# A two-stage transformer kernel: 24-row layout transfers, score matmuls over 96 and 128 rows, second-stage weights in four portions

**Profiler page.** How to read it: one execution, slowest core, us unless ns; L and a number is a source line. 1 busy time by engine, 2 the same in 40 slices (tenths; PEclk the granted TensorE clock), 3 DMA queues, 4 the chain that set the end, 5 groups by cost and what they waited for, 6 DMA issues and landing times.

```text
span 357.7 us, 7074 instructions; the slowest of 8 cores (348.4 to 357.7 us)
## 1 busy us (share of the span) xinstructions
PE 290.2 (81%) x2456; PEld 175.6 (49%) x2456; DVE 235.5 (66%) x855; ACT 220.3 (62%) x435; POOL 181.3 (51%) x203
## 2 busy tenths in 40 slices
PE   5852749985998787996598898998999989979765
PEld 2330215332344133354565576666765766658554
DVE  2692948675457675556777768577675777775443
ACT  1150017553446387783377987978969789687722
POOL 5500003238123349993468687667866796670000
PEclk9695555898559899999699999999999999999999
DMA  6135562653020000011010011101110111111201
GB/s 164 32 102 128 163 227 80 177 158 103 8 56 11 4 0 1 2 32 31 0 36 21 20 33 32 36 6 35 32 34 6 36 32 34 27 26 35 50 5 30
DMA packets 15325, 18.30 MB, mean 51 GB/s; under 512 B 5153, under 2 KB 10926, under 8 KB 15290
## 3 DMA queue, kind: packets, MB, share of 16 engines
q1 hardware_dynamic: 15290, 17.86, 18.8%
HBM read 10.87 MB, written 2.10 MB: 36 GB/s over the span
## 4 chain that ended last, share of the span: by engine, by line
PE 38%; ACT 24%; DVE 12%; issue 9%; DMA 7%; POOL 6%; SPq 3%; ACTq 0%; DVEq 0%; POOLq 0%
ACT PX L1177 6%; PE ps L448 5%; PE ps L597 5%; PE ps L541 4%; PE ps L512 4%; PE ps L495 4%; PE ps L648 3%; DVE PX L921 3%; PE ps L710 3%; PE ps L612 3%; PE ps L632 2%; ACT L1089 2%; ACT G L1217 2%; ACT L1217 2%; DMA QA<-NMT 2%
## 5 line engine op out<-in xcount | busy, mean ns | idle before, releaser
L857 DVE CUSTOM_DVE_ANT_0 ps<-ps,causal 128x512 f32<-128x512 f32 (+3 forms) x128 | 59.6, 517 | 34.9 <-PE ps L495 34.6
L495 PE MATMUL ps<-KA,QA 72*128 72x512 bf16 (+3 forms) x128 | 42.4, 396 | 12.9 <-DMA KA<-parts 9.3
L512 PE MATMUL ps<-QA,KA 75*128 75x512 bf16 (+3 forms) x128 | 39.5, 360 | 13.2 <-DMA QA<-NMT 9.9
L1376 POOL TENSOR_TENSOR inv<-ss,nhalf 128x16 f32<-128x16 f32 x16 | 46.9, 2928 | 1.3
L1392 POOL TENSOR_TENSOR RS<-RAW,rot 128x512 f32<-128x512 f32 x32 | 44.0, 1380 | 1.0 <-ACT RAW L1167 0.9
L1177 ACT ACTIVATE PX<-PX,nm 128x128 f32<-128x128 f32 x128 | 39.2, 392 | 0.3 <-DVE nm L921 0.3
L1130 ACT ACTIVATE opened<-ps 128x512 f32<-128x512 f32 (+1 forms) x48 | 23.9, 532 | 22.8 <-PE ps L512 22.3
L1130 ACT ACTIVATE PT<-ps 128x512 f32<-128x512 f32 (+1 forms) x48 | 23.8, 533 | 20.4 <-PE ps L512 20.0
L495 PEld LDWEIGHTS ps<-KA,QA 72*128 72x128 bf16 x128 | 13.5, 115 | 41.8 <-DVE nmax L857 15.8
L921 DVE CUSTOM_DVE_ANT_0 PX<-ps,band 128x128 f32<-128x128 f32 x128 | 28.2, 284 | 5.4 <-PE ps L632 5.3
L597 PE MATMUL ps<-wqkv,ZT 128*128 128x512 f32 x64 | 30.9, 605 | 0.4 <-ACT ZT L1141 0.4
(11 more groups left out here) (141 smaller groups left out, 699.6 us busy)
## 6 DMA issues: line engine op xcount, KB each, us to landing
V_even<-V_odd SPq DMA_DIRECT2D x32, 130.0 KB, 2.3
QA<-parts SPq DMA_DIRECT2D x24, 96.0 KB
KA<-parts SPq DMA_DIRECT2D x24, 96.0 KB
parts<-opened SPq DMA_DIRECT2D x4, 384.0 KB, 8.1
wqkv<-in_wqkv SPq DMA_DIRECT2D x1, 1536.0 KB
rot<-in_rot SPq DMA_DIRECT2D x2, 512.0 KB
w<-in_w SPq DMA_DIRECT2D x2, 341.0 KB
X<-in_x SPq DMA_DIRECT2D x2, 256.0 KB, 5.2
```

Of the source, the lines that this page charges most:

```text
L495: last = pe.matmul(dst[:, c0:c0 + w], QA[e][0:QK_ROWS, h % UNIT, qt * P:(qt + 1) * P], KA[e][0:QK_ROWS, h % UNIT, 0:w], start=True, stop=True)
L512: last = pe.matmul(dst[:, c0:c0 + w], KA[e][0:ROWS, h % UNIT, kt * P:(kt + 1) * P], QA[e][0:ROWS, h % UNIT, kt * P:S], start=True, stop=True)
L857: ins = v.tensor_tensor_reduce(for_max(x)[:, c0:c0 + w], for_max(x)[:, c0:c0 + w], causal[:, S - w:S], -1.0, -NEG, ALU.add, ALU.min, nmax[ ...
L1376: g.tensor_tensor(inv[m % 2][:, :], ss[:, :], nhalf[:, :], ALU.pow).then_inc(inv_ready, 1)
```

**Old kernel.**

| what | value |
|---|---|
| time, median of 3 | 358.25 us (358.02 to 361.18) |
| the profiled execution, its time | 359.68 us |
| its span on the slowest core | 357.7 us |
| spans of the 8 cores | 348.4 to 357.7 us |
| mean granted TensorE clock by core | 0.895 to 0.917 |
| busy share: TensorE, VectorE, ScalarE, GpSimd | 81%, 66%, 62%, 51% |
| TensorE waits for DMA QA<-NMT, up to 140 us | 9.9 us |
| TensorE waits for DMA KA<-parts, up to 140 us | 9.3 us |

**Computes.**

```python
# x: (16, 512, 128) float32
def attn(x, wq, wk, wv, wo):            # 16 heads of 8, causal, rotary
    q, k, v = (split_heads(x @ w.T) for w in (wq, wk, wv))
    q, k = q * cos + rotate_half(q) * sin, k * cos + rotate_half(k) * sin
    scores = einsum('bhqd,bhkd->bhqk', q, k) / sqrt(8)
    p = softmax(where(causal_mask, min, scores))
    return merge_heads(p @ v) @ wo.T

def layer(x, ...):                      # run twice: 8 heads of 64, window 64
    q, k, v = split(shift_token(x) @ wqkv)
    q, k = rotary_xpos(l2norm(q) * qs, l2norm(k) * ks)
    x = x + local_attention(q, k, v) @ wo
    h = layernorm(shift_token(x)) * lg + lb
    a, g = split(h @ w1 + b1)
    return x + (a * gelu(g)) @ w2 + b2

x = x + attn(layernorm(x), ...)
x = x + layer(layer(layernorm(x), ...), ...)
```

**Patch.** The parts of k are stored to DRAM so that the three parts of an element are neighbouring rows. Each of the six layout transfers of a unit then has a source of 24 plain rows: k to 24 rows in a block, q to every third row. Before, each transfer of q had a source of 8 rows repeated three times. The maxima and the ones move from rows 72 to 74 to rows 96 to 98. The maximum scores are computed over rows 0 to 95 and the others over all 128 rows; rows without content are cleared once, by VectorE for QA and by ScalarE for KA, and the first layout waits for that. The weights of the second stage come in four portions: band, one rotary table and scales behind the maxima of unit 0, each layer's wqkv behind units 1 and 2, and all else behind unit 3. The tables are scaled as soon as the first portion is in; the unscaled table is loaded once and not twice. The definitions of the two new semaphores and two wait counts that follow from the above are left out.

```diff
 SPLIT = 3
 QK_ROWS = SPLIT * SPLIT * E1
-ROWS = QK_ROWS + SPLIT
+MAX_ROWS = 96
 SEG = {0: (0, 512), 1: (512, 384), 2: (1024, 256), 3: (896, 128)}
 CHUNKS = ((0,), (1, 3), (2,))
...
             "lx_tr", "lx_ready", "lgate_mm", "lup_mm", "lgelu", "lhid", "ldown_mm", "lz_out"))
         fin, y_out = sem("fin"), sem("y_out")
-        N_CONST = 5 + L * 9
+        N_CONST = 1 + L + 9
         N_MADE = LANES * 2 + 5
 
...
 
                 sp.wait_ge(parts[z], w + 1)
-                sp.dma_start(parts_dram[z][w].rearrange("(a p) (h s) -> (p h) a s", a=SPLIT, h=H1),
-                             qkp[z][:, w, :, :]).then_inc(stored[w][z], 16)
+                if w == 0:
+                    sp.dma_start(parts_dram[z][0].rearrange("(a p) (h s) -> (p h) a s", a=SPLIT, h=H1),
+                                 qkp[z][:, 0, :, :]).then_inc(stored[0][z], 16)
+                else:
+                    rows = parts_dram[z][1].rearrange("(p a) (h s) -> a p h s", a=SPLIT, h=H1)
+                    for a in range(SPLIT):
+                        sp.dma_start(rows[a], qkp[z][:, 1, a, :]).then_inc(stored[1][z], 16)
 
             def lay_out(u):
...
                 for w in range(2):
                     if h0 == 0:
-                        sp.wait_ge(stored[w][z], 16)
-                    for a in range(SPLIT):
-                        r0 = a * SPLIT * E1
+                        sp.wait_ge(stored[w][z], 16 * (1, SPLIT)[w])
+                    for o in range(SPLIT):
                         if w == 0:
-                            src = parts_dram[z][0, a * E1:(a + 1) * E1, cols]
-                            src = src.rearrange("(o p) c -> o p c", o=1).to_broadcast([SPLIT, E1, UNIT * S])
-                            dst = QA[e][r0:r0 + SPLIT * E1, :, :]
+                            dst = QA[e][o:QK_ROWS:SPLIT, :, :]
                         else:
-                            src = parts_dram[z][1][:, cols]
-                            dst = KA[e][r0:r0 + SPLIT * E1, :, :]
-                        sp.dma_start(dst, src).then_inc(laid[e], 16)
+                            dst = KA[e][o * SPLIT * E1:(o + 1) * SPLIT * E1, :, :]
+                        sp.dma_start(dst, parts_dram[z][w][:, cols]).then_inc(laid[e], 16)
 
             def lay_maxima(u):
...
                 sp.wait_ge(nmt_ready, u + 1)
                 for a in range(SPLIT):
-                    sp.dma_start(QA[e][QK_ROWS + a:QK_ROWS + a + 1, :, :],
+                    sp.dma_start(QA[e][MAX_ROWS + a:MAX_ROWS + a + 1, :, :],
                                  NMT[a * H1 + h0:a * H1 + h0 + UNIT, :]).then_inc(nm_laid[e], 16)
 
...
 
                 if u == 0:
-                    shared = ((band[:, :, :], t["band"]),
-                              (wqkv[:, :, :], t["wqkv"].rearrange("l d n -> d l n")),
-                              (lgb[:, :, :], t["lgb"]),
-                              (b1[:, :, :, :], t["b1"]),
-                              (G[TAIL:TAIL + 1, 2, :], t["one_row"]))
-                    for dst, src in shared:
+                    sp.dma_start(band[:, :, :], t["band"]).then_inc(consts, 16)
+                    sp.dma_start(rot[:, 0, :, :, :, :], t["rot"]).then_inc(rope2_in, 16)
+                    sp.dma_start(scl[:, :, :, :], t["scl"][:, 0:4:2, :].rearrange("(o l) n e -> o l n e", o=1)
+                                 .to_broadcast([P, L, 2, E2])).then_inc(rope2_in, 16)
+                elif u <= L:
+                    sp.dma_start(wqkv[:, u - 1, :], t["wqkv"][u - 1]).then_inc(consts, 16)
+                elif u == L + 1:
+                    w2_rows = t["w2"][:, 0:2 * P, :].rearrange("l (c p) n -> c p l n", p=P)
+                    for dst, src in ((wo2[:, :, :, :], t["wo2"].rearrange("l (j p) n -> p l j n", p=P)),
+                                     (lgb[:, :, :], t["lgb"]),
+                                     (b1[:, :, :, :], t["b1"]),
+                                     (G[TAIL:TAIL + 1, 2, :], t["one_row"]),
+                                     (w1[:, :, :], t["w1"].rearrange("l d n -> d l n")),
+                                     (w2[:, :, 0, :], w2_rows[0]),
+                                     (w2[:, :, 1, :], w2_rows[1]),
+                                     (w2[0:TAIL, :, 2, :], t["w2"][:, 2 * P:HID, :].rearrange("l p n -> p l n")),
+                                     (w2[TAIL:TAIL + 1, :, 2, :], t["b2"].rearrange("(o l) n -> o l n", o=1))):
                         sp.dma_start(dst, src).then_inc(consts, 16)
-                elif u <= L:
-                    l = u - 1
-                    sp.dma_start(rot[:, l, :, :, :, :], t["rot"]).then_inc(consts, 16)
-                    for n in range(2):
-                        sp.dma_start(scl[:, l, n, :],
-                                     t["scl"][l:l + 1, 2 * n, :].to_broadcast([P, E2])).then_inc(consts, 16)
-                    sp.dma_start(wo2[:, l, :, :], t["wo2"][l].rearrange("(j p) n -> p j n", p=P)).then_inc(consts, 16)
-                    sp.dma_start(w1[:, l, :], t["w1"][l]).then_inc(consts, 16)
-                    for c, (c0, w) in enumerate(CH):
-                        sp.dma_start(w2[0:w, l, c, :], t["w2"][l, c0:c0 + w, :]).then_inc(consts, 16)
-                    sp.dma_start(w2[TAIL:TAIL + 1, l, 2, :], t["b2"][l:l + 1, :]).then_inc(consts, 16)
 
             def shift_tokens(m):
...
             sp.dma_start(seen_t[:, :], t["seen_t"]).then_inc(masks_in, 16)
             sp.dma_start(identb[:, :], t["identb"]).then_inc(masks_in, 16)
-            for e in range(RING):
-                sp.dma_start(KA[e][QK_ROWS:ROWS, :, :], t["ones"]).then_inc(ones_in[e], 16)
             for w in range(2):
                 store(0, w)
+            sp.wait_ge(cleared, 2 * RING)
             for u in range(RING):
                 lay_out(u)
+            for e in range(RING):
+                sp.dma_start(KA[e][MAX_ROWS:MAX_ROWS + SPLIT, :, :], t["ones"]).then_inc(ones_in[e], 16)
             for w in range(2):
                 store(1, w)
...
                     qt = NT - 1 - r
                     c0, w = SEG[r][0] - base, SEG[r][1]
-                    last = pe.matmul(dst[:, c0:c0 + w], QA[e][0:QK_ROWS, h % UNIT, qt * P:(qt + 1) * P],
-                                     KA[e][0:QK_ROWS, h % UNIT, 0:w], start=True, stop=True)
+                    last = pe.matmul(dst[:, c0:c0 + w], QA[e][0:MAX_ROWS, h % UNIT, qt * P:(qt + 1) * P],
+                                     KA[e][0:MAX_ROWS, h % UNIT, 0:w], start=True, stop=True)
                 last.then_inc(scored, 1)
 
...
                 for kt in CHUNKS[c]:
                     c0, w = SEG[kt][0] - base, SEG[kt][1]
-                    last = pe.matmul(dst[:, c0:c0 + w], KA[e][0:ROWS, h % UNIT, kt * P:(kt + 1) * P],
-                              QA[e][0:ROWS, h % UNIT, kt * P:S], start=True, stop=True)
+                    last = pe.matmul(dst[:, c0:c0 + w], KA[e][:, h % UNIT, kt * P:(kt + 1) * P],
+                              QA[e][:, h % UNIT, kt * P:S], start=True, stop=True)
                 last.then_inc(scored_t, 1)
 
...
                 moments(z, in_stats, in_mean, in_var)
 
+            for e in range(RING):
+                v.memset(QA[e][P // 2:P, :, :].bitcast(F32), 0.0).then_inc(cleared, 1)
             open_moments(0)
             normalise(0, in_rstd, in_ln)
...
 
 
+            def clear_keys():
+
+                zeros = nparts[P // 2:P, :, :].rearrange("p t c -> p (t c)").bitcast(F32)
+                zeros = zeros.unsqueeze(1).to_broadcast([P // 2, UNIT, S // 2])
+                a.wait_ge(first_made, 2)
+                for e in range(RING):
+                    a.copy(KA[e][P // 2:P, :, :].bitcast(F32), zeros).then_inc(cleared, 1)
+
             def open_xt(z):
                 a.wait_ge(in_tr[z], 1)
...
 
             load_exp()
+            clear_keys()
             open_xt(0)
             for z in range(LANES):
...
             def scale_tables():
 
-                g.wait_ge(consts, 16 * N_CONST)
-                for l in range(L):
+                g.wait_ge(rope2_in, 16 * 2)
+                for l in range(L)[::-1]:
                     for tt in range(NT):
-                        m = g.tensor_tensor(rot[:, l, tt, :, :, :], rot[:, l, tt, :, :, :],
+                        m = g.tensor_tensor(rot[:, l, tt, :, :, :], rot[:, 0, tt, :, :, :],
                                             scl[:, l, :, :].unsqueeze(1).to_broadcast([P, 2, 2, E2]), ALU.mult)
                 m.then_inc(tables, 1)
```

More of the change, by code:

```diff
@@ L265, in build @@
         consts, first_made, made, tables = sem("consts"), sem("first_made"), sem("made"), sem("tables")
+        cleared, rope2_in = sem("cleared"), sem("rope2_in")
         x_in = by_lane("x_in")
@@ L1126, in head_exp @@
                     for w in range(2):
-                        a.wait_ge(stored[w][LANES - 1], 16)
+                        a.wait_ge(stored[w][LANES - 1], 16 * (1, SPLIT)[w])
                 c0, w = SEG[CHUNKS[c][0]][0], sum(SEG[kt][1] for kt in CHUNKS[c])
```

**Effect.** The edit saved 3.7% of the run time.

| | before | changed |
|---|---|---|
| time, median | 360.66 us (358.02 to 363.0, 5 runs) | 345.22 us (344.75 to 347.08, 5 runs) |
| the profiled execution, its time | 359.68 us | 347.08 us |
| its span on the slowest core | 357.7 us | 345.4 us |
| spans of the 8 cores | 348.4 to 357.7 us | 336.7 to 345.4 us |
| mean granted clock by core | 0.895 to 0.917 | 0.931 to 0.949 |

The ratio is 0.963, with a 95% interval of 0.959 to 0.968; it goes by the fast runs and not by the two medians, whose quotient would be 0.957. The changed kernel is faster by 3.7%. The 358.25 us that the forecast starts from was the median of the first three runs of the kernel before; with two more it is 360.66 us.

The account below looks back on a forecast made before the run. The prediction took the first stage to be bound by TensorE's half clock and by waits for maxima, weights and table scaling. Sum: 358.25 - 8 - 4 - 2 + 1 = 345.25, about 345 us, range 334 to 354 us.

Parts of the forecast that it names:

- the clock: First stage, 52 to 66 and 88 to 106 us: more rows raise TensorE's half clock, saving 8 us of about 32.
- the scaling of the tables: First stage, GpSimd: scaling moves ahead into idle time, saving 4 of the 9.8 us that weights and scaling hold.
- smaller portions and layouts: First stage: smaller portions and layouts that issue sooner take about 2 us from the 6.81 us of unit 0's maxima transfer.
- the clearing and the stores: Clearing the tiles at the start and two more stores for k cost about 1 us.
- its way to a slower end: First stage: clock stays half, wqkv and last portion delay layouts and maxima, clearing delays the opening; about 363 us.

**Why the prediction was right in its time and wrong in its sizes.**

The forecast was 345 us, within 334 to 354, and 345.22 was measured. The sum behind it was 8 us from the clock, 4 us from the scaling of the tables, 2 us from smaller portions and layouts, and 1 us lost to the clearing and the stores. The time was hit, but the terms were not: errors in them cancelled, which is luck.

**The main cause.** The change takes 12 us out of the part before the second stage, by three parts that work together; no part alone gives it. The second stage began at 124.0 us before and at 111.8 us after (median of the cores), and took 228.8 us either way. In later runs, judged by spans of cores with a mean granted clock above 0.885, the changed kernel's median was 341.8 us and the kernel before 353.0 us beside it. With the old layouts put back it was 350.6 us, with the old order of the weights 347.0 us, and with the old row counts 346.9 us (this one from four core spans only). These three were run in a set of their own, with the kernel before at 352.1 us, so their losses are good to about 1 us. The layouts are the largest part: 8.8 us are lost without them, against 5.2 us without the portions and 5.1 us without the rows. These losses add to 19 us, more than the gain of 11.2, so they cannot be added up. The times of the slowest core say the same: with any one part undone the ratio to the kernel before was 0.990 to 0.999, with all three parts 0.973 (0.964 to 0.983). Alone, with the clearing of the tiles still in, the rows gave nothing (352.2 beside 352.1 us), the layouts 3.7 us, and the portions cost 4.3 us.

**The layouts were mis-sized, and for the wrong reason.** The prediction let them share 2 us, for being issued sooner. They aren't: a layout transfer of q takes 713 ns of the issuing queue after and 702 before, and the first is issued at 23.9 us after and 23.4 before. What changed is how fast they drain. From 24 to 45 us, old layouts (rows and portions new) had moved 2.77 to 2.88 MB, depending on the core, and the whole change 3.23 to 3.39 MB. A store queued behind the layouts landed 11.9 to 14.3 us after its issue with the old ones and 3.5 to 5.5 us with the new ones. The transfer of unit 0's maxima comes behind them too. Every kernel with the new layouts began the exponentials' matmuls at 47 to 48 us, and every one without at 52 to 55 us (medians of the cores). The order and the stores of k's parts changed with the source of q, and no run parts the two. The Trainium skill, page "DMA: Bandwidth & Descriptors", section "Why a DMA increments its semaphore by 16 and not by 1", says that a transfer is spread over the largest number of engines, up to 16, that divides the slowest dimension of both sides. By that rule, as an estimate, the old q transfer, whose source begins with three repeats, would go over 3 engines and the new one of 24 rows over 12. The trace is in line with it in the amount moved, 2.81 against 3.30 MB on one core of each; it doesn't show single engines.

**The clock: mechanism right, size too large.** The prediction said that matmuls over 72 and 75 rows keep the clock at 0.50 however dense they are, and that wider ones would raise it, for 8 us. With the layouts and portions new and the rows old, TensorE was busy for all 8 us from 52 to 60 us at a granted clock of 0.50. With the rows new as well it was at 0.99 from 52 to 56 us. But from the first exponentials' matmul to the first value matmul only 1.8 us are saved, since at full clock VectorE's maxima, 1.9 us a head (59.3 us for 32 heads), set the pace: from 52 us to the first value matmul, on the slowest core, VectorE was busy with them for 5.69 us of 6.10 and TensorE for 5.12. Another 2.8 to 4.5 us come later: without the rows the stretch from the value matmuls to the second stage is 62.9 us, with them 58.4 (new layouts, old portions), and 61.0 and 58.2 with new portions and old layouts. The clock recovers sooner there, on the slowest cores after 4 us at 0.50 (88 to 92 us) in the changed kernel and after 16 us (88 to 104 us) in the kernel before; but cores of one kernel differ by some 6 us in this stretch, so this size is rough. With only the old row counts put back, 5.1 us were lost, of the 8 expected. The Trainium skill, page "TensorE: Matmul & The Clock Gate", Part 1, has the default state as 1.2 GHz and activity as what releases it. The trace agrees for the wide matmuls (0.50 from 48 to 52 us, 0.99 from 52 to 56 us), and differs for the narrow ones: 8 us of full occupation there left it at 0.50. So the busy share of the profile alone does not tell whether the clock will rise.

**The portions: right direction, part of it given back.** The prediction took 4 us for moving the scaling of the tables ahead. Undone, 5.2 us are lost. With the layouts alone new, GpSimd was seen to stand 7.08 us for the last weights and to scale for 5.49 us with the causal selection behind it, and the stretch to the second stage grew from 60.4 to 62.9 us. The sum had no term for what stands behind the fourth portion: on the slowest core of the changed kernel, the transfer of maxima issued after it held the chain for 5.15 us (2.8 to 5.2 us over the cores), TensorE was busy for 0.82 us of 4.00 from 84 to 88 us, and the clock was at 0.50 from 88 to 92 us. The prediction named this as a part of its way to a slower end; it is in the trace, only smaller than the gain. That the portion is the cause is read from the order of issue and was not tried by moving it. With the portions alone new, the median core span was 357.3 us against 353.0 before. Its profiled execution shows where a part of that lies: 2.0 us in the opening and 0.6 us between the value matmuls and the second stage; the rest was not found.

**The cost at the start had about the expected size.** The clearing was to cost 1 us with the stores. In the three kernels with old layouts and the clearing the exponentials' matmuls began at about 54 us, 2 us later than in the kernel before. Of this, 1.2 us are lost ahead of the first layout, which was issued at 24.6 us in each of them and at 23.4 us in the kernel before (medians of the cores). With the rows alone new, the clearing is the only work that was added ahead of it (the transfers of ones went behind it). What of the rest is due to the four transfers of ones, which now go behind the layouts and ahead of the second lane's stores, was not taken apart.

**What to carry to other kernels.**

Look at how the first dimension of a small, repeated transfer is laid out before counting its issue time: a backlog of layouts delays every short transfer behind it, and here its removal was the largest part of the gain. When the granted clock stays at half through dense work, look at how many rows the matmuls span; padding them with zero rows cost no time in the matmul here (the shortest for the exponentials took 217 ns and the longest 634 ns, over 75 rows and over 128). Such parts should be tried together as well as alone, since a gain in one stretch can be lost at the next wait.

**What the runs showed of the hardware.**

- The clock followed the rows that a matmul spans, zeros included. With the new layouts and portions and matmuls over 72 and 75 rows, all eight cores stayed at 0.50 from 52 to 60 us with TensorE busy for 8.00 us of 8.00. In the same kernel with 96 and 128 rows all eight were at 0.88 to 1.00 from 52 to 56 us, and with 96 and 99 rows the four cores that were not held at 0.81 were at 0.94 to 1.00 there. Which of the two widened matmuls does it was not told apart; the 96-row ones alone, busy for 9.2 us of 12 from 32 to 44 us, did not raise it.
- A granted clock of 0.81 also occurred, and what brings it on was not found. In the first comparison the changed kernel had none of its 40 core spans under a mean clock of 0.885. Later it had 8 of 40, and the kernel before 1 of 56 beside it; in another set of runs it was 46 of 200 for the kernel before and 28 of 32 with the rows old and the rest new. The Trainium skill, page "TensorE: Matmul & The Clock Gate", Part 1, tells of a current limit of 13/16 that takes a whole die once three of its cores run dense matmuls. The value agrees, 0.81.
